# FFN units: the second down column ahead of the last up product, and a new turn of the PSUM pairs

### What is the reference?

```python
x = x + _L0_xattn_ref(_layernorm(x), ctx_4096, ...)
x = x + _L0_ffn_ref(_layernorm(x), ...)
x = x + _L1_xattn_ref(_layernorm(x), ctx_4096, mask, ...)
x = x + _L1_ffn_ref(_layernorm(x), ...)

def _L1_ffn_ref(x, gate_w, gate_z, gate_s, up_w, up_z, up_s, down_w, down_z, down_s):
    # x: 1024 tokens x 512; weights are 4-bit integers, with a zero and a scale
    # for each group of 128 rows of contraction; inner width 1792
    gate_proj = dequantize(gate_w, gate_s, gate_z, 128, x.dtype)
    up_proj = dequantize(up_w, up_s, up_z, 128, x.dtype)
    down_proj = dequantize(down_w, down_s, down_z, 128, x.dtype)
    gate = silu(jnp.dot(x, gate_proj))
    up = jnp.dot(x, up_proj)
    return jnp.dot(gate * up, down_proj)
```

### What was edited?

In a unit's order of items D1 comes before U3, on TensorE and on VectorE, except on TensorE in the last unit. The pairs are no longer taken in turn: two tables, for even and odd units, give the pair of each item. In them the pair that holds U3, which VectorE sums and multiplies in place, is used again at position 4 of the next unit (before: the pair of U3, at position 10, was used again at position 2), and the pair of item 0 is used again at position 3. What TensorE waits for is derived from the tables by `holder`.

```diff
         ORDER = (("G", 0), ("E", 2), ("G", 1), ("E", 3), ("G", 2), ("G", 3),
-                 ("U", 0), ("U", 1), ("U", 2), ("D", 0), ("U", 3), ("D", 1))
+                 ("U", 0), ("U", 1), ("U", 2), ("D", 0), ("D", 1), ("U", 3))
         ITEMS = len(ORDER)
         LAST = UNITS - 1
+        SUM, SIDE = ITEMS - 1, ITEMS - 2
+        FIRST_PAIRS = (0, None, 2, None, 1, 0, 2, 3, 1, 0, 2, 3)
+        PAIRS = ((1, 0, 2, 1, 3, 0, 2, 1, 3, 0, 2, 1), (3, 0, 2, 3, 1, 0, 2, 3, 1, 0, 2, 3))
+
+        def order(i, p):
+
+            return ORDER[:SIDE] + (ORDER[SUM], ORDER[SIDE]) if p is None and i == LAST else ORDER
+
+        def pair_of(i, p, pos):
+
+            if p is None and i == 1:
+                return FIRST_PAIRS[pos]
+            return PAIRS[i % 2][pos if pos < ITEMS else 8 + pos % 4]
+
+        def holder(i, p, pos):
+
+            q = pair_of(i, p, pos)
+            for back in range(pos - 1, -1, -1):
+                if not skipped(i, p, back) and pair_of(i, p, back) == q:
+                    return i, back
+            for back in range(ITEMS - 1, -1, -1):
+                if not skipped(i - 1, p, back) and pair_of(i - 1, p, back) == q:
+                    return i - 1, back
...
-        V_POS, A_POS = (1, 2, 4, 5, 7, 8, 11), (0, 3, 6, 9)
+        V_POS, A_POS = (1, 2, 4, 5, 7, 8, SIDE), (0, 3, 6, 9)
...
@@ vector, unit @@
                 dve.wait_ge(s_tv, by_vector(n, 8))
                 if p is None and i == LAST:
                     return
-                take(i, p, 10, None, scale(KT + 3), upped, in_place=True)
+                take_down(i, p, SIDE, 1, p is None and i == 1)
+                take(i, p, SUM, None, scale(KT + 3), upped, in_place=True)
                 dve.wait_ge(s_u3, n + 2)
                 dve.wait_ge(s_si, n + 2)
                 dve.wait_ge(s_hl, n)
-                times_silu(i, slice(0, TOK), pair[10 % 4][:], None)
-                take_down(i, p, 11, 1, p is None and i == 1)
+                times_silu(i, slice(0, TOK), pair[pair_of(i, p, SUM)][:], None)
...
@@ tensor, unit @@
-                for pos, (kind, k) in enumerate(ORDER):
+                for pos, (kind, k) in enumerate(order(i, p)):
...
-                    elif pos >= 4:
-                        taken(i, p, pos - 4)
-                    elif not (p is None and i == 2 and pos in (1, 3) and skipped(1, None, pos)) or True:
-                        taken(i - 1, p, pos + 8)
+                    else:
+                        taken(holder(i, p, pos)[0], p, holder(i, p, pos)[1])
...
-                    both(i - {"G": 0, "U": 0, "D": 1, "E": 2}[kind], p, pos % 4, kind, k)
+                    both(i - {"G": 0, "U": 0, "D": 1, "E": 2}[kind], p, pair_of(i, p, pos), kind, k)
```

More of the change, by code:

```diff
@@ L404, in last_bank @@
         def last_bank(c, h):
-            return 2 * ((14 + LAST_DOWN.index(c)) % 4) + h
+            return 2 * pair_of(LAST, None, ITEMS + 2 + LAST_DOWN.index(c)) + h
         def out_bank(t):
@@ L888, in up_ready @@
                 if p is not None or i >= 2:
-                    act.wait_ge(s_it, 4 * KT if p is None and i == 2 else item(unit_at(p, i) - 2, 10))
+                    act.wait_ge(s_it, 4 * KT if p is None and i == 2 else item(unit_at(p, i) - 2, SUM))
                 ready(i, p, UP, 1, s_uu)
@@ L942, in take @@
                 act.wait_ge(s_it, item(unit_at(p, i), pos))
-                act.activation(dst, pair[pos % 4][:], ACT.Copy, scale=scale).then_inc(s_ta, 1)
+                act.activation(dst, pair[pair_of(i, p, pos)][:], ACT.Copy, scale=scale).then_inc(s_ta, 1)
             def hidden_hi(i, p):
@@ L1016, in _ @@
             act.wait_ge(s_it, item(LAST, 13))
-            act.activation(tmp_b, pair[13 % 4][:], ACT.Copy, scale=down_s[:, 1 - LAST % 2, 3:4]).then_inc(s_ta, 1)
+            act.activation(tmp_b, pair[pair_of(LAST, None, 13)][:], ACT.Copy, scale=down_s[:, 1 - LAST % 2, 3:4]).then_inc(s_ta, 1)
             act.wait_ge(s_ds, UNITS)
@@ L1241, in take @@
             def take(i, p, pos, dst, scale, acc, in_place=False):
-                cur = pair[pos % 4][:]
+                cur = pair[pair_of(i, p, pos)][:]
                 dve.wait_ge(s_it, item(unit_at(p, i), pos))
@@ L1256, in take_down @@
                     dve.wait_ge(s_it, item(n, pos))
-                    dve.tensor_scalar(accT[:, c, :], pair[pos % 4][:], scale, None, ALU.mult).then_inc(s_tv, 1)
+                    dve.tensor_scalar(accT[:, c, :], pair[pair_of(i, p, pos)][:], scale, None, ALU.mult).then_inc(s_tv, 1)
                 else:
@@ L1337, in last_sum @@
             def last_sum(h):
-                cur = bank[2 * (10 % 4) + h][:]
+                cur = bank[2 * pair_of(LAST, None, SIDE) + h][:]
                 if h == 0:
-                    dve.wait_ge(s_it, item(LAST, 10))
+                    dve.wait_ge(s_it, item(LAST, SIDE))
                     dve.wait_ge(s_hl, LAST)
@@ L1355, in _ @@
             last_lo(0)
-            take_down(LAST, None, 11, 1, False)
+            take_down(LAST, None, SUM, 1, False)
             last_lo(1)
             dve.wait_ge(s_it, item(LAST, 12))
-            dve.scalar_tensor_tensor(out=accT[:, 2, :], in0=pair[12 % 4][:], scalar=down_s[:, 1 - LAST % 2, 2:3],
+            dve.scalar_tensor_tensor(out=accT[:, 2, :], in0=pair[pair_of(LAST, None, 12)][:], scalar=down_s[:, 1 - LAST % 2, 2:3],
                                      in1=accT[:, 2, :], op0=ALU.mult, op1=ALU.add).then_inc(s_tv, 1)
@@ L1363, in _ @@
                 dve.wait_ge(s_it, item(LAST, 13) + KT * h + LAST_DOWN.index(c) + 1)
-                dve.wait_ge(s_tv, by_vector(LAST, 11) + 1)
+                dve.wait_ge(s_tv, by_vector(LAST, SIDE) + 1)
                 if c == 3:
@@ L1556, in taken @@
             def taken(i, p, pos):
-                if pos == 10:
+                if pos == SUM:
                     pe.wait_ge(s_hm, unit_at(p, i) + 2)
@@ L1566, in unit @@
                 n = unit_at(p, i)
-                for pos, (kind, k) in enumerate(ORDER):
+                for pos, (kind, k) in enumerate(order(i, p)):
                     if skipped(i, p, pos):
                         continue
-                    if p is None and i == 1 and pos < 6:
+                    if p is None and i == 1 and pos in (0, 2, 4, 7):
                         if pos == 0:
@@ L1577, in unit @@
                         if pos == 4:
-                            pe.wait_ge(s_ta, by_scalar(1, 0))
-                        if pos == 5:
                             pe.wait_ge(s_tv, 4)
-                    elif p is None and i == 1 and pos == 7:
-                        pe.wait_ge(s_tv, 5)
-                        pe.wait_ge(s_hm, 2)
-                    elif pos >= 4:
-                        taken(i, p, pos - 4)
-                    elif not (p is None and i == 2 and pos in (1, 3) and skipped(1, None, pos)) or True:
-                        taken(i - 1, p, pos + 8)
+                        if pos == 7:
+                            pe.wait_ge(s_tv, 5)
+                            pe.wait_ge(s_hm, 2)
+                    else:
+                        taken(holder(i, p, pos)[0], p, holder(i, p, pos)[1])
                     if pos == 0:
@@ L1717, in _ @@
                 taken(LAST, None, pos - 4)
-                both(LAST - 1, None, pos % 4, "E", k)
+                both(LAST - 1, None, pair_of(LAST, None, pos), "E", k)
             for h in range(2):
@@ L1726, in _ @@
                         elif c == 3:
-                            pe.wait_ge(s_tv, by_vector(LAST, 11))
+                            pe.wait_ge(s_tv, by_vector(LAST, SIDE))
                         elif c == 1:
-                            pe.wait_ge(s_tv, by_vector(LAST, 11) + 1)
+                            pe.wait_ge(s_tv, by_vector(LAST, SIDE) + 1)
                         else:
@@ L1737, in _ @@
                     h = t // HALF
-                    pe.wait_ge(s_tv, by_vector(LAST, 11) + 1 + (2, 5)[h])
+                    pe.wait_ge(s_tv, by_vector(LAST, SIDE) + 1 + (2, 5)[h])
                     pe.wait_ge(s_pa, LAST + h)
```

### What did one profiled run look like?

How to read it: one execution, slowest core, us unless ns; L and a number is a source line. 1 busy time by engine, 2 the same in 40 slices (tenths; PEclk the granted TensorE clock), 3 DMA queues, 4 the chain that set the end, 5 groups by cost and what they waited for, 6 DMA issues and landing times.

```text
span 871.8 us, 14112 instructions
## 1 busy us (share of the span) xinstructions
PE 830.1 (95%) x3984; PEld 679.2 (78%) x3984; DVE 556.0 (64%) x974; ACT 539.0 (62%) x1785; POOL 550.1 (63%) x557
## 2 busy tenths in 40 slices
PE   6899999999989999999999999999996899999995
PEld 5687888788878888888888888888885667777774
DVE  5505531432566666666666666666666799999996
ACT  4533672134677677767776677776674476767663
POOL 3332452212477777777777777777765368999985
PEclk9999999999999999999999999999999999999998
DMA  8511011003566666666667766667654023333302
GB/s 272 169 49 62 1 49 49 24 25 96 147 187 188 191 186 192 185 181 192 190 181 217 217 189 188 188 187 216 202 155 147 15 106 121 137 144 144 144 1 96
DMA packets 73224, 122.74 MB, mean 141 GB/s; under 512 B 8078, under 2 KB 45838, under 8 KB 73167
## 3 DMA queue, kind: packets, MB, share of 16 engines
q1 hardware_dynamic: 73166, 122.10, 46.4%
HBM read 86.41 MB, written 35.65 MB: 140 GB/s over the span
## 4 chain that ended last, share of the span: by engine, by line
PE 66%; DVE 15%; DMA 7%; ACT 4%; issue 3%; POOL 2%; SPq 2%; DVEq 0%; POOLq 0%; ACTq 0%
PE pair L1381 16%; PE pair L1383 16%; PE pair L1382 16%; PE pair L1537 5%; PE pair L1631 4%; DVE kv L1245 4%; DMA land<-block_bounce 4%; PE pair L1538 4%; DMA block_bounce<-tb 2%; DVE pair L1245 2%; DVE tb L1262 2%; ACT kv L943 2%; SPq L464 1%; ACT prob L872 1%; PE pair L1398 1%
## 5 line engine op out<-in xcount | busy, mean ns | idle before, releaser
L1381 PE MATMUL pair<-split,xnT_hi 128*128 128x512 f32 x288 | 114.2, 397 | 0.3 <-issue 0.3
L1382 PE MATMUL pair<-split,xnT_hi 128*128 128x512 f32 x288 | 112.1, 389 | 0.0
L1383 PE MATMUL pair<-split,xnT_lo 128*128 128x512 f32 x288 | 112.1, 389 | 0.0
L847 ACT ACTIVATE headT<-land 128x512 f32<-128x512 f32 x64 | 40.4, 632 | 100.8 <-DMA land<-block_bounce 87.5
L1381 PE MATMUL pair<-split,aoT_hi 128*128 128x512 f32 x256 | 100.2, 391 | 0.0
L1383 PE MATMUL pair<-split,aoT_lo 128*128 128x512 f32 x256 | 100.1, 391 | 0.0
L1382 PE MATMUL pair<-split,aoT_hi 128*128 128x512 f32 x256 | 100.1, 391 | 0.0
L872 ACT ACTIVATE prob<-pair,nmax 128x128 f32<-128x128 f32 x256 | 89.9, 362 | 13.5 <-DVE nmax L1209 13.3
L1537 PE MATMUL pair<-xnT_hi,split 128*128 128x512 f32 x224 | 89.5, 399 | 6.7 <-DVE tb L1262 3.2
L626 POOL TENSOR_TENSOR prob<-prob,rinv 128x512 f32<-128x512 f32 x64 | 66.6, 1041 | 37.1 <-DVE rinv L1179 37.0
L1538 PE MATMUL pair<-xnT_lo,split 128*128 128x512 f32 x224 | 87.4, 390 | 0.0
(11 more groups left out here) (153 smaller groups left out, 2177.0 us busy)
## 6 DMA issues: line engine op xcount, KB each, us to landing
block_bounce<-tb SPq DMA_DIRECT2D x244, 128.0 KB, 2.3
land<-block_bounce SPq DMA_DIRECT2D x61, 512.0 KB, 3.5
raw<-in_wqo_dram SPq DMA_DIRECT2D x62, 256.0 KB, 3.1
kv<-in_ffn_w_dram SPq DMA_DIRECT2D x14, 768.0 KB, 4.4
kv<-in_ffn_z_dram SPq DMA_DIRECT2D x14, 768.0 KB, 5.6
resid<-in_x_dram SPq DMA_DIRECT2D x2, 1024.0 KB, 8.9
kv<-in_ctx_dram SPq DMA_DIRECT2D x1, 2048.0 KB, 9.4
out_dram<-resid SPq DMA_DIRECT2D x8, 256.0 KB, 2.3
```

Source lines behind the costliest of these rows:

```text
L1381: pe.matmul(dst, l_hi, r_hi, start=first, stop=False)
L1382: pe.matmul(dst, l_hi, r_lo, start=False, stop=False)
L1383: return pe.matmul(dst, l_lo, r_hi, start=False, stop=last)
```

### What were the times without the change?

| | before |
|---|---|
| time, median of 3 runs | 874.53 us (872.3 to 875.42) |
| the profiled execution: time, span | 873.61 us, 871.8 us |
| 740 to 760 us: PE, DVE, ACT, POOL busy | 19.20, 18.96, 14.60, 18.19 of 20 us |
| same stretch: granted TensorE clock | 1.00 |
| VectorE's `take` with an add (L1245), gate and up items | 1282 ns each |
| waits for VectorE's multiply (L1262) that TensorE shows, 660 to 850 us | 3.2 us in 8 waits, longest 0.4 |
| waits for any engine that VectorE shows, 710 to 845 us | 0.2 us in 1 wait |

### What was expected?

The prediction took VectorE, 11.81 us a turn, to bound the FFN units. Saved waits of 1.65 us less 0.3 us left 1.3 us of 874.5: predicted 873.2 us, range 870.5 to 875.5.

### Faster or slower?

About level: a run takes 0.22% less time than it did.

The changed kernel took 872.96 us (median of 20 runs, 869.72 to 874.24) beside 874.49 us before (20 runs). The ratio is 0.9978, with a 95% interval of 0.9970 to 0.9987: a gain of 1.1 to 2.6 us, small but clear of the noise.

The account below looks back on a forecast made before the run.

Parts of the forecast that it names:

- VectorE was the bound of a unit in the hardware loop, and the loop through TensorE and ScalarE only almost as long: FFN units: VectorE's nine operations fill the 11.81 us turn; a second loop through TensorE and ScalarE is almost as long.
- the gain would be small, because VectorE was nearly full: FFN units: the change takes no operation from VectorE, filled nearly end to end; gain 1.3 us of 874.5, 0.15%.
- what is saved is that wait: 0.17 us in each of five unrolled units, 0.1 us in each of eight of the loop: VectorE's wait for ScalarE ahead of the second up item, in unrolled and loop units: 1.65 us saved in all.
- 0.3 us in all goes back for the further wait that the moved down take brings: On VectorE, the moved down take's further wait, now exposed behind the last up item, costs 0.3 us.
- the later rounding of the hidden values could make ScalarE late for the first up item: ScalarE late, VectorE waiting 0.35 us in each of 13 units: 4.6 us, 879.1 us; chance of over 0.5% slower 0.09.
- the dependent steps of VectorE stay the same in number, and its order brings nothing: VectorE's order within a unit: moving the down take leaves the number of dependent steps the same; no gain counted.

### Why was the prediction right, and where it was off?

The main cause of the measured 0.9978: before, the pair of PSUM banks that VectorE sums and multiplies in place was wanted back by the second gate product of the next unit, and a closed loop of waits ran from the multiply over the gate products, the first up product, ScalarE's take of it and the last VectorE operations to the next multiply. That loop was the longest of a unit, 11.81 and 11.91 us in turn. The change opened it and left VectorE's nine operations, 11.66 and 11.75 us, as the bound. With half of one down take (0.53 us of VectorE's work a unit) left out, the kernel before took 873.92 us beside 874.05 (ratio 1.0005, 0.9990 to 1.0019), while the changed kernel fell from a ratio of 0.9978 to 0.9914. So VectorE's work had slack before and has none after. The unit went from one bound to another that lies only 0.15 us below it, which is why taking away the wait that TensorE's matmuls showed, 0.4 us a unit, brought so little.

**That VectorE was the bound of a unit in the hardware loop, and the loop through TensorE and ScalarE only almost as long.** Wrong in its first half: with 0.53 us less of VectorE's work the turn was 11.92 us where it had been 11.91, so the loop of waits was the bound there as well, and not in the unrolled units alone. The prediction took VectorE to be full because the lengths of its rows add up to the turn of 11.81 us. But the row of five items, 6.84 us long, holds the gaps between them (five operations of 1.28 us are 6.4), and other rows overlap. The forecast counted a gain in these units all the same, so the step cost it little.

**That the gain would be small, because VectorE was nearly full.** Right. VectorE was busy 18.96 of 20 us, the change took no operation from it, and only its wait ahead of the second up item could be saved.

**That what is saved is that wait: 0.17 us in each of five unrolled units, 0.1 us in each of eight of the loop.** Right in kind, too small in size. Multiply to multiply fell by 0.24 us in the unrolled units (11.55 to 11.31) and by 0.15 us in those of the loop. Over the 11 intervals that is 1.96 us, of which 1.24 in the eight of the loop. Four unrolled units gained and not five: in unit 1, the first of them, VectorE waits 0.26 us for ScalarE before and after. The size failed because only the idle time was counted. An operation that waits for nothing begins before the one in front of it has ended, as the down takes did already: the row of the first began at 746.61, while the multiply, at 745.47 for 1.22 us, ran to 746.69. So its step is about 1.2 us and not the 1.28 of its length, and that overlap is gained along with the wait: from the last gate item to the second up item the step fell from about 1.35 to 1.20 us in the loop and from 1.43 to 1.20 in an unrolled unit. The Trainium skill (VectorE: DVE Perf Modes, "The DRAIN you can't avoid") has it that a next operation "that is not held starts earlier" than the pipe of the one in front is empty, and the trace agrees, with 1.14 to 1.20 us from start to start. The same section found that semaphores between operations cost nothing extra; here an operation that waits for the one in front starts 1.31 us or more after it, and the measurement decides.

**That 0.3 us in all goes back for the further wait that the moved down take brings.** It did not show in the sum. The gap ahead of that take is 0.21 us in every second unit of the loop where the gap ahead of the sum had been about 0.12. But the step from the sum to the multiply, which before was 1.33 and 1.42 us in turn, is 1.31 to 1.32 in every unit after. The two differences, 0.09 us each, cancel. Both also stand in the kernel that has the new order but keeps the four pairs in strict rotation, so they come with VectorE's order; why they cancel was not tested. With this term at nothing, four unrolled units of 0.24 us and 1.24 us in the loop make the 2.2 us that the traces place in the units. So both sizes were off in the same direction, and the gain forecast was 1.3 us where the traces place 2.2. The medians differ by 1.5 us, with an interval of 1.1 to 2.6; that the forecast of 873.2 us came within 0.3 us of the measured median is in part luck.

**That the later rounding of the hidden values could make ScalarE late for the first up item.** It did not come about. ScalarE takes that item 1.5 us earlier after the multiply than before (4.90 against 6.43 us), still waits 0.34 us for its product, and ends at 751.51, some 0.3 us before VectorE starts on it at 751.8. The later down products found their operands ready: no wait of TensorE for them shows.

**That the dependent steps of VectorE stay the same in number, and its order brings nothing.** Right. With the new order of items alone, and the pairs in strict rotation, the kernel took 873.4 us, ratio 0.9992 (0.9979 to 1.0005), and the twelve multiplies spread over 129.59 us, as before (129.57). With the old order, and only the pair of the multiply passed over once, it took 884.45 us, ratio 1.0127, since the second down column's pair was then wanted before VectorE had taken it: TensorE's second gate product began 2.47 us after the multiply's start and not 1.27.

### What carries over to other kernels?

Where a wait lies on a loop, what is gained by taking it away is not the wait but the distance to the next bound: work out the turn of the fullest engine by its start-to-start steps, and compare it with the loop. To learn which of two nearly equal bounds holds, shorten an operation that lies on only one of them and see whether the turn moves. And in a rotation of a few buffers, giving one item longer means giving another shorter; it has to be one whose taker comes early.

### What did the runs show of the hardware that was not expected?

In the changed kernel the chain of waits names TensorE for the whole of a stretch in which VectorE is the bound. The chain over 757 to 804 us, by line:

```profile
by line: PE pair L1560 53.2%; PE pair L1561 47.3%; issue 0.0%
```

The windows view shows TensorE busy for 46.99 of these 47 us (columns: window, length, then PE, PEld, DVE, ACT, POOL busy with instruction counts, TensorE's granted clock, DMA share, GB/s), first for the changed kernel, then for it with half a down take less:

```profile
757.00:804.00 47.00, 46.99 (x195) 34.94 (x194) 44.68 (x38) 32.54 (x45) 43.77 (x25) 1.00 0.36 134
```
```profile
757.00:804.00 47.00, 47.00 (x204) 36.86 (x203) 44.72 (x39) 33.40 (x46) 45.69 (x27) 1.00 0.36 134
```

And yet, with 0.53 us less of VectorE's work a unit, TensorE did 204 matmuls in the same 47 us instead of 195, at the same granted clock of 1.00. Its busy time covers the stalls, because the rows of the matmuls overlap: each is shown 0.39 us long, and in free running the next starts 0.23 us after it. Where the next comes later its row can still begin just as this one ends, and the stall shows only at the weight load, as in this place of the changed kernel:

```profile
747.57 0.39 PE L1561 MATMUL pair<-xnT_lo,split 128*128 128x512 f32 x1
747.96 0.19 PEld L1560 LDWEIGHTS pair<-xnT_hi,split 128*128 128x128 f32 x1 [0.43 <-DVE kv L1268]
747.96 0.50 PE L1560 MATMUL pair<-xnT_hi,split 128*128 128x512 f32 x1
```

Over 660 to 850 us the weight loads of the changed kernel waited 10.7 us in 28 waits for VectorE's takes (before: 5.2 in 12), where the matmul rows show no such wait. The Trainium skill (Perfetto Trace Analysis, "Tensor Engine Instruction (MATMUL, LD_WEIGHTS)") says that the end of a matmul in the profile is estimated and not observed. These runs agree that the row is no measure of the stall: the count of matmuls in a window and the waits of the weight loads tell more than the busy time.

The same nine operations of VectorE took 11.31 to 11.32 us in an unrolled unit of the changed kernel and 11.66 and 11.75 us in one of the hardware loop. The difference lies at four of the five places where an operation waits for the one in front of it: it starts 1.31 to 1.32 us after it in an unrolled unit and 1.39 to 1.41 us in the loop (ahead of the moved down take 1.50 in every second unit). At the fifth, the multiply behind the sum, it is 1.32 us in both. In the loop the value that a wait compares with comes from the loop's counter and is no constant, but the multiply's waits do so too, and no run tested it: the cause is open.
